# Weights quantised in four parts within a stage's first steps, and other slots for some of the mixer's matmul jobs

### What does this kernel compute?

```python
def kernel_ref(x, ...):
    x = x + 0.5 * ffn(layernorm(x), w_gate, w_up, w_down)
    x = x + mixer(layernorm(x), norm_w, norm_b, in_proj_w, conv_w, conv_b, x_proj_w, dt_proj_w, dt_proj_b, A_log, D_param, out_proj_w)
    x = x + 0.5 * ffn(layernorm(x), w_gate, w_up, w_down)
    return x                                     # x: (8, 1024, 256) float32

def fp4_quant_dequant(x):                        # blocks of 16 along the last dim
    xb = x.reshape(shape[:-1] + (shape[-1] // 16, 16))
    scale = jnp.maximum(jnp.max(jnp.abs(xb), axis=-1, keepdims=True) / 6.0, 1e-12)
    xn = xb / scale
    idx = jnp.searchsorted(_MID, jnp.abs(xn))    # _GRID = 0, 0.5, 1, 1.5, 2, 3, 4, 6
    return (_GRID[idx] * jnp.sign(xn) * scale).reshape(shape)

def fp4_linear(x, w):
    return jnp.einsum('bsk,nk->bsn', fp4_quant_dequant(x), fp4_quant_dequant(w))

def ffn(x, w_gate, w_up, w_down):                # w_gate, w_up: (704, 256); w_down: (256, 704)
    h = jax.nn.silu(fp4_linear(x, w_gate)) * fp4_linear(x, w_up)
    return fp4_linear(h, w_down)

def mixer(h, ...):                               # 512 inner channels, 16 states, 4 taps
    h = (h - mu) * jax.lax.rsqrt(var + EPS) * norm_w + norm_b
    x, z = jnp.split(h @ in_proj_w, 2, axis=-1)
    x = jax.nn.silu(causal_depthwise_conv(x, conv_w, conv_b))
    xp = x @ x_proj_w                            # dt_r (64), Bm (16), Cm (16)
    delta = jax.nn.softplus(dt_r @ dt_proj_w + dt_proj_b)
    y = selective_scan(x, delta, -jnp.exp(A_log), Bm, Cm, D_param)
    return (y * jax.nn.silu(z)) @ out_proj_w
```

### What does the change do?

The function `prepare` becomes a class whose pieces are called within the steps of FFN1 (steps -5 to 7). The weights are quantised in four parts of 1024, 1024, 768 and 1408 elements a partition (gate and up as one matrix of 1408 rows in 11 groups of 128, and down). The rounding to the grid takes two operations with a square from ScalarE (as the activations already had it) in place of four. Their loads stand in the queues of ScalarE and SyncE; the loads of the mixer's parameters come at step 0. Transposes go four to a PSUM bank with one copy for the bank. The first matmul of gate and up waits for the first two parts, its last third for the third, and the down projection of step 2 for the fourth. The constants of the mixer are built in steps 1 to 7. In the mixer, jobs D4, D5, P3, C4 to C7, X0, D0, D1 and B0 to B3 are in other slots or in another order. Removed code is shown for the rounding and VectorE's order, the wait and the list.

```diff
-MAGIC = 1.5 * 2.0**22
-EXPONENT = 0x7F800000
...
-        def to_grid(w):
-            xs, es = xn[w][:, :], e[w][:, :]
-            dve.wait_ge(divided, w + 1)
-            then(nc.vector.tensor_scalar(es.bitcast(I32), xs.bitcast(I32), EXPONENT, None, ALU.bitwise_and))
-            then(nc.vector.tensor_scalar(es, es, 1.0, None, ALU.max))
-            then(nc.vector.scalar_tensor_tensor(xs, es, MAGIC, xs, ALU.mult, ALU.add))
-            then(nc.vector.scalar_tensor_tensor(xs, es, MAGIC, xs, ALU.mult, ALU.subtract, reverse1=True))
-            nc.vector.tensor_tensor(blocks(raw[w][:, :]), blocks(xs), spread(scale[w][:, :]), ALU.mult)\
-              .then_inc(quantised, 1)
-        block_scales(0)
-        block_scales(1)
-        to_grid(0)
-        block_scales(2)
-        dve.wait_ge(ident_done, 1)
-        nc.vector.tensor_reduce(red8[:, :], ident[:, :].rearrange("p (n d) -> p d n", d=NCH), AX_X, ALU.add)\
-          .then_inc(red8_done, 1)
-        to_grid(1)
-        to_grid(2)
...
+    PARTS = ((0, 4), (4, 8), (8, 11))
...
+        widths = [(hi - lo) * D for lo, hi in self.PARTS] + [self.ND * F]
+        self.raw = [a.sb(f"raw{w}", [P, n]) for w, n in enumerate(widths)]
+        self.xn = [a.sb(f"scaled{w}", [P, n]) for w, n in enumerate(widths)]
+        self.square = [a.sb(f"square{w}", [P, n], BF16) for w, n in enumerate(widths)]
...
+    def sync(self, sp, j):
+        if j == -5:
+            g = (self.F // P) * P
+            half = self.F - g
+            second = self.raw[1][:, :].rearrange("p (s d) -> p s d", d=self.D)
+            sp.dma_start(second[:, 0:1, :], self.rows(self.w_gate, 512, g)).then_inc(self.loaded[1], 16)
+            sp.dma_start(second[0:half, 1:2, :], self.rows(self.w_gate, g, self.F)).then_inc(self.loaded[1], 16)
+            sp.dma_start(second[half:P, 1:2, :], self.rows(self.w_up, 0, P - half)).then_inc(self.loaded[1], 16)
+            sp.dma_start(second[:, 2:4, :], self.rows(self.w_up, P - half, 3 * P - half)).then_inc(self.loaded[1], 16)
+        if j == 0:
...
+    def scalar_loads(self, act):
+        half = P - (self.F - (self.F // P) * P)
+        act.dma_start(self.raw[0][:, :].rearrange("p (s d) -> p s d", d=self.D), self.rows(self.w_gate, 0, 512))\
+           .then_inc(self.loaded[0], 16)
+        act.dma_start(self.raw[2][:, :].rearrange("p (s d) -> p s d", d=self.D),
+                      self.rows(self.w_up, half + 2 * P, self.F)).then_inc(self.loaded[2], 16)
+        act.dma_start(self.raw[3][:, :].rearrange("p (s f) -> p s f", s=self.ND),
+                      self.w_down.rearrange("(s p) f -> p s f", p=P)).then_inc(self.loaded[3], 16)
...
+    def to_grid(self, dve, w):
+        V = self.nc.vector
+        xs, k = self.xn[w][:, :], self.square[w][:, :]
+        dve.wait_ge(self.squared, w + 1)
+        self.dve_then(dve, V.scalar_tensor_tensor(xs, k, KNEE, xs, ALU.add, ALU.add))
+        self.dve_then(dve, V.scalar_tensor_tensor(xs, k, KNEE, xs, ALU.add, ALU.subtract, reverse1=True))
+        V.tensor_tensor(blocks(self.raw[w][:, :]), blocks(xs), spread(self.scale[w][:, :]), ALU.mult)\
+         .then_inc(self.quantised, 1)
+    def vector(self, dve, j, point):
+        at = (j, point)
+        if at == (-3, 0):
+            self.block_scales(dve, 0)
+        elif at == (-2, 0):
+            self.block_scales(dve, 1)
+            self.block_scales(dve, 2)
+            self.to_grid(dve, 0)
+        elif at == (-1, 0):
+            self.to_grid(dve, 1)
+        elif at == (-1, 1):
+            self.to_grid(dve, 2)
+            self.block_scales(dve, 3)
+        elif at == (0, 1):
+            self.to_grid(dve, 3)
+        elif at == (2, 0):
+            dve.wait_ge(self.ident_done, 1)
+            self.nc.vector.tensor_reduce(self.red8[:, :], self.ident[:, :].rearrange("p (n d) -> p d n", d=NCH),
+                                         AX_X, ALU.add).then_inc(self.red8_done, 1)
...
+    def gpsimd(self, pool, j):
+        G, const, ident = self.nc.gpsimd, self.const, self.ident
+        if j == -4:
+            G.memset(ident[:, :], 0.0).then_inc(self.ident_zero, 1)
+            pool.wait_ge(self.ident_zero, 1)
+            G.affine_select(out=ident[:, :], in_=ident[:, :], compare_op=ALU.not_equal, fill=1.0,
+                            base=0, pattern=[[-1, P]], channel_multiplier=1).then_inc(self.ident_done, 1)
...
+        elif j == -3:
+            self.divide(pool, 0)
+        elif j == -2:
+            self.divide(pool, 1)
+            self.divide(pool, 2)
+        elif j == 0:
+            self.divide(pool, 3)
+        elif 1 <= j <= 4:
+            v = const.sel[:, j - 1, :].rearrange("p (n d) -> p n d", d=NCH)
+            for s in range(3):
+                self.pool_then(pool, G.affine_select(out=v, in_=v, compare_op=ALU.not_equal, fill=1.0,
+                                                     base=-(32 * s + 8 * (j - 1)), pattern=[[0, NST], [-1, NCH]],
+                                                     channel_multiplier=1))
+        elif 5 <= j <= 6:
+            v = const.sel_bc[:, j - 5, :].rearrange("p (n d) -> p n d", d=NCH)
+            self.pool_then(pool, G.affine_select(out=v, in_=v, compare_op=ALU.not_equal, fill=1.0,
+                                                 base=-(RANK + NST * (j - 5)), pattern=[[-1, NST], [0, NCH]],
+                                                 channel_multiplier=1))
+        elif j == 7:
+            pool.wait_ge(self.red8_done, 1)
+            for i in range(4):
+                G.tensor_copy(const.red[:, i, i, :], self.red8[:, :])
+    def bank_of(self, n):
+        return (0, 5, 1, 2, 3, 7, 0, 5, 7)[n]
+    def turn_part(self, pe, w):
+        pe.wait_ge(self.quantised, w + 1)
+        lo, hi = self.PARTS[w]
+        for k in range(self.D // P):
+            to = self.psum[:, self.bank_of(2 * w + k), :]
+            for g in range(hi - lo):
+                ins = self.nc.tensor.transpose(to[:, g * P:(g + 1) * P],
+                                               self.raw[w][:, g * self.D + k * P:g * self.D + (k + 1) * P],
+                                               self.ident[:, :])
+            ins.then_inc(self.turned, 1)
+    def tensor(self, pe, j, point):
+        at = (j, point)
+        if at == (-1, 0):
+            pe.wait_ge(self.ident_done, 1)
+            self.turn_part(pe, 0)
+            self.turn_part(pe, 1)
+        elif at == (0, 1):
+            self.turn_part(pe, 2)
+        elif at == (1, 0):
+            pe.wait_ge(self.quantised, 4)
+            pe.wait_ge(self.kept, 6)
+            for n in range(3):
+                to = self.psum[:, self.bank_of(6 + n), :]
+                for i in range(2):
+                    k = 2 * n + i
+                    c = min(P, self.F - k * P)
+                    for s in range(self.ND):
+                        col = (i * self.ND + s) * P
+                        ins = self.nc.tensor.transpose(to[0:c, col:col + P],
+                                                       self.raw[3][:, s * self.F + k * P:s * self.F + k * P + c],
+                                                       self.ident[:, :])
+                ins.then_inc(self.turned, 1)
...
+    def square_of(self, act, w):
+        act.wait_ge(self.divided, w + 1)
+        self.nc.scalar.activation(self.square[w][:, :], self.xn[w][:, :], ACT.Square, scale=ROOT)\
+            .then_inc(self.squared, 1)
+    def keep_part(self, act, w):
+        lo, hi = self.PARTS[w]
+        for k in range(self.D // P):
+            n = 2 * w + k
+            act.wait_ge(self.turned, n + 1)
+            self.nc.scalar.activation(self.wgu[:, k, lo * P:hi * P], self.psum[:, self.bank_of(n), 0:(hi - lo) * P],
+                                      ACT.Copy).then_inc(self.kept, 1)
+    def scalar(self, act, j, point):
+        at = (j, point)
+        A, const = self.nc.scalar, self.const
+        if at == (-3, 0):
+            self.scalar_loads(act)
+        elif at == (-2, 0):
+            self.square_of(act, 0)
+            self.square_of(act, 1)
+        elif at == (-1, 0):
+            self.keep_part(act, 0)
+            self.square_of(act, 2)
+        elif at == (-1, 1):
+            self.keep_part(act, 1)
+        elif at == (0, 0):
+            self.keep_part(act, 2)
+            act.wait_ge(self.kept, 6)
+            act.dma_start(self.wgu_out, self.wgu[:, :, :]).then_inc(self.stored, 16)
+        elif at == (0, 1):
+            self.square_of(act, 3)
+        elif at == (1, 0):
...
+        elif at == (2, 0):
+            act.wait_ge(self.mixer_loaded, self.mixer_loads)
+            A.activation(self.alog_nd[:, :].rearrange("g (n d) -> g n d", d=NCH),
+                         self.alog[:, :].rearrange("g (d n) -> g n d", d=NCH), ACT.Copy).then_inc(self.alog_sorted, 1)
+        elif at == (3, 1):
+            act.wait_ge(self.alog_turned, 1)
+            A.activation(const.aneg[:, :], self.psum[:, 0, 0:self.DI // NCH], ACT.Exp).then_inc(self.alog_exp, 1)
+            act.wait_ge(self.alog_exp, 1)
```

(174 more changed lines are left out.)

179 lines of the change are left out of this document (9 added, 170 removed).

### What does the profiler show before the change?

How to read it: one execution, slowest core, us unless ns; L and a number is a source line. 1 busy time by engine, 2 the same in 40 slices (tenths; PEclk the granted TensorE clock), 3 DMA queues, 4 the chain that set the end, 5 groups by cost and what they waited for, 6 DMA issues and landing times. The chain is left out here.

```text
span 3135.4 us, 31534 instructions
## 1 busy us (share of the span) xinstructions
PE 2657.7 (85%) x10285; PEld 1379.8 (44%) x10285; DVE 2657.3 (85%) x2498; ACT 1692.0 (54%) x2302; POOL 2149.1 (69%) x1283
## 2 busy tenths in 40 slices
PE   2999999967878978978978978978877669999998
PEld 1566657633314414414414414414412215666665
DVE  6788875549999999999999999999999996777775
ACT  3444444446665665666666666656665534444442
POOL 4566664348877877777777777777878864655553
PEclk9999999988978979979978979968976769999999
DMA  3011111037786786786786686776686760101100
GB/s 108 21 47 45 51 57 34 21 90 189 170 198 163 181 196 162 175 200 162 177 198 162 175 200 161 174 190 170 166 198 167 170 165 27 31 31 34 33 28 20
DMA packets 173144, 387.95 MB, mean 124 GB/s; under 512 B 22470, under 2 KB 89990, under 8 KB 172742
## 3 DMA queue, kind: packets, MB, share of 16 engines
q1 hardware_dynamic: 155302, 367.12, 47.1%
q10 hardware_dynamic: 17696, 19.01, 2.0%
HBM read 308.33 MB, written 52.56 MB: 115 GB/s over the span
## 5 line engine op out<-in xcount | busy, mean ns | idle before, releaser
L1320 POOL TENSOR_TENSOR mix_scan<-mix_scan,mix_bc 128x1024 f32<-128x1024 f32 x512 | 1205.2, 2357 | 394.7 <-DVE mix_scan L1404 394.1
L1404 DVE TENSOR_TENSOR_SCAN mix_scan<-mix_decay,ps_all 128x1024 f32<-128x1024 f32 x512 | 1170.2, 2285 | 62.1 <-ACT mix_decay L1360 19.4
L1459 PE MATMUL ps_all<-mix_stack,mix_sel 96*128 96x512 bf16 x1024 | 367.8, 447 | 366.1 <-DVE mix_scan L1404 352.8
L776 PE MATMUL ps_all<-ffn_w_gate_up,ffn_xT 128*128 128x512 f32 (+1 forms) x1536 | 650.6, 560 | 12.2 <-DVE ffn_h L514 9.9
L1415 DVE TENSOR_TENSOR ps_all<-ps_all,mix_bc 128x1024 f32<-128x1024 f32 x512 | 618.3, 1208 | 38.8 <-PE ps_all L1459 38.1
L1360 ACT ACTIVATE mix_decay<-mix_decay,mix_a_neg 128x1024 f32<-128x1024 f32 x512 | 573.7, 1141 | 118.9 <-DMA mix_decay<-delta_rows 117.9
L776 PEld LDWEIGHTS ps_all<-ffn_w_gate_up,ffn_xT 128*128 128x128 f32 x1536 | 277.5, 191 | 242.6 <-issue 198.2
L1459 PEld LDWEIGHTS ps_all<-mix_stack,mix_sel 96*128 96x128 bf16 x1024 | 78.8, 103 | 672.5 <-DVE mix_scan L1404 551.3
L514 DVE TENSOR_TENSOR ffn_h<-ffn_silu_gate,ps_all 128x704 f32<-128x704 f32 x128 | 113.6, 888 | 274.5 <-ACT ffn_silu_gate L697 271.0
L1441 PE MATMUL ps_all<-mix_scan,mix_red 128*32 128x512 f32 x2048 | 339.8, 745 | 4.8 <-POOL mix_scan L1320 4.8
L654 POOL TENSOR_TENSOR ffn_h_scaled<-ffn_h,ffn_h_recip 128x1408 f32<-128x1408 f32 x64 | 168.6, 2635 | 243.4 <-ACT ffn_h_recip L746 243.4
(11 more groups left out here) (137 smaller groups left out, 3692.4 us busy)
## 6 DMA issues: line engine op xcount, KB each, us to landing
mix_decay<-delta_rows SPq DMA_DIRECT2D x512, 512.0 KB, 7.3
mix_stack<-mix_parts SPq DMA_DIRECT2D x384, 64.0 KB, 2.0
delta_rows<-mix_delta SPq DMA_DIRECT2D x32, 512.0 KB, 3.1
ffn_x<-_attn_hidden_states_dram SPq DMA_DIRECT2D x32, 256.0 KB, 3.1
after_ffn<-ffn_y SPq DMA_DIRECT2D x32, 256.0 KB, 3.1
normed_ffn<-ffn_y_normed SPq DMA_DIRECT2D x32, 256.0 KB, 3.2
mix_x_tokens<-normed_ffn SPq DMA_DIRECT2D x32, 256.0 KB, 12.4
mix_x_residual<-after_ffn ACTq DMA_DIRECT2D x32, 256.0 KB, 4.1
```

The source lines that it names most:

```text
L776: ins = M(psG[:, lo:hi], xT[:, j % 2, (t * KX + k) * P:(t * KX + k + 1) * P], wgu[:, k, lo:hi], start=(k == 0), stop=(k == KX - 1))
L1320: G.tensor_tensor(wt, wt, bc[r % 2][:, 1, :], ALU.mult).then_inc(hc_done, 1)
L1404: V.tensor_tensor_scan(w[:, slot % RING, :], da[:, slot % SPREADS, :], ps_du[:, slot % 2, :], 0.0, ALU.mult, ALU.add).then_inc(scan_done, 1)
L1459: ins = M(ps_du[:, slot % 2, h * 512:(h + 1) * 512], const.sel[0:SEL, i, :], stack[:, c % 2, q, h * 512:(h + 1) * 512], start=True, stop=True)
```

### How fast was the old version?

| | before |
|---|---|
| measured, median of 3 runs (lowest to highest) | 3139.1 us (3138.5 to 3139.45) |
| the profiled execution's own time | 3137.2 us |
| its span | 3135.4 us |
| PE busy | 2657.7 us (85%) |
| DVE busy | 2657.3 us (85%) |
| POOL busy | 2149.1 us (69%) |
| ACT busy | 1692.0 us (54%) |

### Faster or slower?

The edit saved 1.8% of the run time.

The kernel took 3083.05 us (median; 3079.81 to 3084.31) beside 3139.27 us for the kernel before: a ratio of 0.9819, with a 95% interval of 0.9807 to 0.9831. The profiled execution has a span of 3081.0 us, 54.4 us less.

The account below looks back on a forecast made before the run. It took VectorE's serial weight work to bound the start and TensorE to bound FFN1 by 140 us. Start -19 us and mixer -4 us made -23 us, so 3116 us, range 3098 to 3131.

Parts of the forecast that it names:

- -19 us for the start: Start and FFN1: first matmul earlier by 34 us, less 8, 4 and 3 us given back in the first steps.
- -4 us for the mixer: Mixer: other slots remove VectorE's waits for TensorE, perhaps 0.5 us a batch, -4 us in eight batches.
- one wait of 1.06 us: Mixer: VectorE's wait for TensorE, given as an example of waits that other slots can remove.
- 0.5 us a batch: Mixer: the waits perhaps removed by other slots, -4 us in eight batches.
- an estimated 34 us: Start: time of the first gate and up matmul, 67.98 us before, for a gain of 34 us.
- 9 us of loading, 6 of scales, 7 of rounding and scaling and 6 of token work: Start: work ahead of the first matmul; scales about 2 us for each of three parts, rounding 3.5 for each of two.
- counted at 1.15 us: Start: a VectorE pass over 1024 elements, taken from 2.29 us for 2048.
- +15 us predicted: First steps of FFN1: losses of 8 us for VectorE work, 4 for transposes, 3 for selections and constants.
- counted at 4 us: FFN1's steps: 18 transposes inside them, a loss of 4 us.
- 8 and 3 had been predicted: FFN1's first steps: +8 us for parts 2 and 3 on VectorE, +3 for GpSimd's selections and ScalarE's constants.
- The selections: FFN1's steps 1 to 7: GpSimd's 14.4 us of selections, with ScalarE's constants a loss of 3 us.

### Why was the prediction wrong on the size, and right on the direction?

The prediction was 3116 us with a range of 3098 to 3131, and the kernel took 3083.05 us. It was made of two terms, -19 us for the start and -4 us for the mixer; the span's parts show -27.3 and -25.8 us. Both terms had the right sign; the mixer's was mis-sized most, by 22 us.

**The mixer, -4 us predicted, -25.8 us measured.** This is the step that failed. The prediction had the kind of gain right, waits of VectorE for TensorE that other slots remove, and mis-sized it: it took one wait of 1.06 us as typical, allowed 0.5 us a batch, and had no term for TensorE's clock. The larger waits were elsewhere: VectorE's product of slot 16 waited about 2.4 us in six of eight batches. (The scan behind it waited 1.36 us more for ScalarE, but that wait stayed: 8.4 us over the batches before, 9.6 us after.) The main cause is the move of job D4, 1.1 us of TensorE's work at full clock, from slot 14 to slot 13. Around slots 14 and 15 of the six middle batches TensorE's granted clock is 0.50 of full speed; in the rows of the third batch it falls within an idle time of TensorE of 2.46 us, which follows one of 1.16 us. In that stretch D4 took 2.07 us and job P2, behind it in the same slot, 3.78 us, so the matmuls for VectorE's product of slot 16 came late. Moved one slot up, D4 fills part of TensorE's gap and takes 1.12 us at full clock; the stretch at half clock shrinks from 10 to 6.8 us, and the product of slot 16 waits no more (14.5 us in sum before). With D4 alone put back into slot 14, in the kernel after, the kernel took 3105.24 us, 22 us more (20 us when each is taken against the kernel before in its own runs), with the 10 us at half clock back and 16.2 us of waits in slot 16. That the low clock is needed for this cost, and not the slot alone, one batch shows: in the first batch of the kernel before D4 and P2 stood in slot 14 behind the same 2.46 us of idle time, the clock stayed at 1.00, they took 1.12 and 2.00 us, and the product of slot 16 didn't wait. The Trainium skill, TensorE: Matmul & The Clock Gate, section What's actually happening, states that the chip gates this clock by how busy TensorE has recently been; the rows agree as far as the fall within idle time goes, with 10 us at 0.50, and leave open in which batches it falls, as below.

**A second cause in the mixer** is the move of four conv jobs and X0 by one slot. With them alone put back the kernel took 3089.72 us, 6.7 us more (4.4 us against the kernel before in its own runs, in intervals that overlap), the mixer's scans took 4.2 us more, and VectorE's scan of slot 21 waited 0.66 us for ScalarE's decay in seven batches, 4.6 us in sum. D4's 21.6 us and these 4.2 us of the scans' time add up to the 25.8 us; as kernels with one and the same list differ by up to 10 us in the mixer, that they match so well is luck.

**What the weights did to the mixer: they didn't speed it up.** With the new weights and the old list, the time from the first scan to the last was 1873.3 us beside 1872.0 us before, and the kernel took 3111.82 us, 28 us under before. With the new list alone it took 3101.64 us, 38 us under. The two gains sum to 66 us, 10 us more than the 56 us of both. Of these, 8.8 us are in the mixer (1837.3 us from first to last scan with the list alone, 1846.1 us with both), in batches in which TensorE's clock falls less often: the list alone had two batches, of 228.7 and 228.4 us, without a fall in slots 13 and 33, and one of 230.0 us without the second; the whole change had both falls in every middle batch, and they took 231.4 to 233.0 us.

**The first matmul, an estimated 34 us, measured 32.65 us.** The number held, its sum less so: the terms that it names, 9 us of loading, 6 of scales, 7 of rounding and scaling and 6 of token work, make 28 us, and the other 6 us have no name. Read from VectorE's rows up to 31.3 us, it was idle for 7.6 us, mostly for loads, the scales took 7.2 us, rounding and scaling 8.5 us and the token work 8.1 us; the first matmul came 1.3 us behind. So three of the four terms were too low, and the 6 us without a name covered them by luck. A pass over 1024 elements, counted at 1.15 us, took 1.23 us.

**What the first steps give back, +15 us predicted, +8.0 us measured.** From the first gate and up matmul to the mixer's first scan, TensorE was busy for 593.2 us before and 597.2 us after, and idle for 36.8 and 40.9 us. The 18 transposes within the steps, counted at 4 us, took 2.4 us (0.82 and 1.57 us); what the rest of the 4.0 us of extra work is, these sums don't show. The slower first steps and the building of constants together cost 4.1 us of idle time where 8 and 3 had been predicted. The selections had been priced by a row that wasn't one of their own cost: twelve took 14.40 us while VectorE worked on weights; after, three took 1.49 us, in a gap of VectorE's of 3.83 us. The Trainium skill, SBUF — State Buffer, section Who interferes with whom, states that a VectorE instruction with two inputs in SBUF shares a read port with a GpSimd instruction that reads SBUF, and that one of the two then waits. The traces agree: of the twelve, the four that ran into such a pass took 1.5 to 2.2 us each, and the six beside VectorE's reductions and reciprocal 0.40 us each, as in the gap; the other two, beside the masking and maximum passes with one input, took 1.18 us each.

**The rounding.** With the weights rounded by the four old operations, in the new places, the first matmul came 3.0 us later and the mixer began 7.1 us later. So of the 27.3 us at the start about 7 are the two operations' and 20 the placing, the even split over 128 partitions and the loads together. In whole time this kernel took 3079.16 us, 3.9 us less, since in three of its batches the clock fell neither in slot 13 nor in slot 33, and the mixer took 10.4 us less: in how many batches the clock fell was worth more than the rounding. The new kernel's own runs span 4.5 us (3079.81 to 3084.31 us), so a difference of this size in the total says little; the start's 7.1 us is read from the stage.

**What stays open.** In which batches the clock falls isn't explained. TensorE was idle for 1.41 us ahead of slot 14's first matmul in a batch where the clock fell, and for 1.40 us in one where it stayed at 1.00, with the same jobs in the same order. Nor were the jobs B0 to B3, D0 and D1 in slots 48 to 53 put back alone: before, VectorE waited 2.1 us in slot 52 of one batch, a wait that stands only in the traces of the two kernels with these jobs in their old slots.

### What carries over to other kernels?

Where a scan on one engine sets the pace and another engine fills in jobs, tabulate the waits by slot over all batches, not one row, and look at the granted clock beside them: a job of 1.1 us behind an idle stretch can cost 2.1 us, and make its neighbour late as well. Put short jobs into the gap rather than behind it. Work that stands ahead of a pipelined stage is better cut to parts that the first steps wait for one by one; what goes into the steps isn't free: here it took 4.0 us of the bound engine's busy time and 4.1 us of its idle time.

### What did the runs show of the hardware?

- The same program text around slots 14 to 16 runs at 0.50 of the clock for 6.8 us in one batch and at 1.00 in another. With the falls of slots 13 and 33 (or 34) a middle batch of the new list took 231.4 to 233.0 us, without them 228.1 to 228.7. Kernels with the same list and another start had none, two or three batches without them, and the mixer's scans took 1846.1, 1837.3 and 1835.7 us.
- A maximum pass of VectorE that begins while a multiplication of GpSimd runs is held up: over 88x2048 elements it took 4.58 us, from 18.40 us on, while the multiplication ran from 17.31 to 21.90 us, and 1.29 us in the second matrix. The masking pass ahead of it, which began at 17.15 us, before the multiplication, took 1.22 us. Rows of the kernel before:

```profile
17.15 1.22 DVE L258 TENSOR_SCALAR prep_binade<-prep_scaled 88x2048 int32<-88x2048 int32 x1
17.31 4.59 POOL L198 TENSOR_TENSOR prep_scaled<-prep_up,prep_recip 88x2048 f32<-88x2048 f32 x1 [1.52 <-DVE prep_recip L253]
...
34.57 1.29 DVE L259 TENSOR_SCALAR prep_binade<-prep_binade 88x2048 f32<-88x2048 f32 x1
```
